# Attention and expert layer on one core: no dummy step before GpSimd's adds, gathers in two lots, and another split of TensorE's first turns

## The edit

It has five edits:

- The dummy step, its memset, its tile and its semaphore are gone. The waits on `yw_s` and `added` stay, now directly in front of the add's transfer.
- The first gathers are 15 and no longer 8: eight as before, then a wait until all 32 shared up-projections are done (`hp`), then seven more.
- A later gather is issued as soon as its buffer is free: tile q (15 or more) goes behind the adds of slot n, where n - 1 is the slot of tile q - 15 (the adds of slot n wait for those of slot n - 1 to have landed).
- `drain()` comes after slots 6, 13 and 20.
- The idle turns at the start are split 16 and 8 in place of 10 and 14.

```diff
-        nop = sb("nop", [P, 1], F32, am)
...
-                for q in range(AHEAD):
+                for q in range(XU):
+                    if q == AHEAD:
+                        pool.wait_ge(s["hp"], G * NF)
                     gather(q)
 
-                nc.gpsimd.memset(nop[:, :], 0.0).then_inc(s["nopped"], 1)
                 last_token = pool.to_reg(B * S - 1)
                 pool.wait_ge(s["outst"], 16 * (G - 1))
                 pool.wait_ge(s["outst_last"], 16)
...
-                        pool.wait_ge(s["nopped"], q + 1)
-                        nc.gpsimd.tensor_tensor(nop[:, :], nop[:, :], nop[:, :], ALU.add).then_inc(s["nopped"], 1)
                         nc.gpsimd.indirect_dma_start(
...
-                    if n % 6 == 5:
+                    if n % 7 == 6:
 
                         nc.gpsimd.drain()
 
-                    for q in range(TILE0[n] + AHEAD, min(TILE0[n + 1] + AHEAD, NBLK)):
-                        gather(q)
+                    for q in range(XU, NBLK):
+                        if SLOT_OF[q - XU] == n - 1:
+                            gather(q)
...
                 pe.wait_ge(s["const"], 2)
-                warm(10)
+                warm(16)
                 turn_context(0)
-                warm(14)
+                warm(8)
                 turn_rows(0)
```

More of the change, by code:

```diff
@@ L233, in xattn_moe_kernel @@
                    ztp z_hi z_lo lg2 l2_s lgt lgc xb2 ws1_in ws2_in ws1_hi ws1_lo ws2_hi ws2_lo hp silu h_hi h_lo_pool h_lo_dve yp half ysum outst outst_last
-                   rexp rdve rpre gates rows_out who_s table_p sorted_s placed ebready b2in we_in0 we_in1 we_ready xsT_p xsT_h xsT_l w1_hi w1_lo w2n_in g1 b1_c hsilu hh_hi_s hh_lo_s g2w p_in0 p_in1 p_hi p_lo p_hi_out p_lo_out g2 yadd yw_s added nopped""".split()
+                   rexp rdve rpre gates rows_out who_s table_p sorted_s placed ebready b2in we_in0 we_in1 we_ready xsT_p xsT_h xsT_l w1_hi w1_lo w2n_in g1 b1_c hsilu hh_hi_s hh_lo_s g2w p_in0 p_in1 p_hi p_lo p_hi_out p_lo_out g2 yadd yw_s added""".split()
         s = {n: sem(n) for n in names}
```

## The program it belongs to

```
x = x + attention(layernorm(x), ctx, ctx, mask)     # 16 heads of 64, 120 context rows for each sequence
x = x + moe(layernorm(x))

logits  = x @ Wg                                    # 8 experts
vals, idx = top_k(softmax(logits), 2)
weights = vals / (sum(vals) + 1e-9)                 # two gates for each row
y   = silu(x @ W1[e] + b1[e]) @ W2[e] + b2[e]       # 1024 hidden columns
out = sum over the two chosen e of weights * y  +  0.1 * (silu(x @ Ws1 + bs1) @ Ws2 + bs2)
```

## Baseline

| what | value |
| --- | --- |
| median of three runs | 633.54 us (632.85 to 639.87) |
| the profiled execution's own time | 632.74 us |
| its span, first to last instruction | 630.7 us |
| PE busy, PEld busy | 605.0 us (96%), 536.5 us (85%) |
| DVE, ACT, POOL busy | 360.8, 372.1, 321.0 us |
| POOL's dummy steps (line 598) | 39, 20.9 us busy |
| POOL's adds into the output (line 599) | 39, 64.9 us busy |
| POOL's gathers (line 576) | 39, 41.5 us busy |

### Profiler output for the unedited kernel

One profiled execution on the slowest core, in us unless ns is written; L12 is line 12 of the kernel. 1 busy time (PEld: TensorE's weight loads), 2 busy tenths in 40 slices (PEclk: granted clock), 3 DMA queues, 4 the chain that ended last, 5 costly groups with the idle time before them and its releaser, 6 DMA issues. The chain is left out here.

```text
span 630.7 us, 13320 instructions
## 1 busy us (share of the span) xinstructions
PE 605.0 (96%) x4711; PEld 536.5 (85%) x4711; DVE 360.8 (57%) x740; ACT 372.1 (59%) x1036; POOL 321.0 (51%) x347
## 2 busy tenths in 40 slices
PE   7999999999999999899999999979998899999996
PEld 6776797779776886698898999979998899999995
DVE  4677526762676355766997435636463556465632
ACT  4778518770677239738338438748574748484741
POOL 4977518874579539636342300344444634454544
PEclk9999999999999999999999999999999999999999
DMA  9401452455335434200434259976969797979442
GB/s 295 132 2 62 136 158 86 140 160 154 108 129 167 151 134 158 78 1 1 138 119 150 87 183 330 360 242 164 357 177 323 180 337 205 338 224 310 106 137 26
DMA packets 57582, 106.35 MB, mean 169 GB/s; under 512 B 8173, under 2 KB 30734, under 8 KB 55598
## 3 DMA queue, kind: packets, MB, share of 16 engines
q1 hardware_dynamic: 42094, 63.44, 31.8%
q10 hardware_dynamic: 7840, 32.30, 13.7%
q0 software_dynamic: 7584, 9.76, 7.9%
HBM read 80.24 MB, written 26.16 MB: 169 GB/s over the span
## 5 line engine op out<-in xcount | busy, mean ns | idle before, releaser
L1107 ACT ACTIVATE pr<-bank_s,nmax 128x120 f32<-128x120 f32 x256 | 88.4, 372 | 42.7 <-DVE nmax L674 42.3
L489 POOL TENSOR_TENSOR pr<-pr,rsum 128x480 f32<-128x480 f32 x64 | 62.7, 988 | 61.5 <-DVE rsum L678 61.0
L1008 DVE TENSOR_TENSOR hh_lo<-hbT,hh_hi 128x512 fp32r<-128x512 f32 x78 | 54.0, 693 | 69.5 <-ACT hh_hi L1237 61.2
L1234 ACT ACTIVATE hbT<-bank_s,b_col 128x256 f32<-128x256 f32 (+1 forms) x120 | 42.6, 421 | 75.0 <-issue 26.2
L598 POOL TENSOR_TENSOR nop<-nop 128x1 f32<-128x1 f32 x39 | 20.9, 535 | 127.4 <-DVE yw L1036 67.6
L599 POOL DMA_INDIRECT out_dram<-yw,xs x39 | 64.9, 1665 | 10.9 <-POOL nop L598 9.2
L576 POOL DMA_INDIRECT xs<-rows_d,sorted_i x39 | 41.5, 1064 | 47.8 <-issue 29.1
L1107 ACT ACTIVATION_READ_ACCUMULATOR pr<-bank_s,nmax 128x1 f32 x256 | 55.6, 217 | 0.0
L1237 ACT ACTIVATE hh_hi<-hbT 128x512 fp32r<-128x512 f32 x78 | 49.3, 632 | 2.5
L1086 ACT ACTIVATE qh<-bank_q,bias_t 128x512 f32<-128x512 f32 x32 | 22.6, 707 | 42.6 <-PE bank_q L306 42.6
L674 DVE TENSOR_REDUCE nmax<-bank_s 128x4 f32<-128x480 f32 x64 | 38.9, 649 | 7.4 <-PE bank_s L1360 6.7
(11 more groups left out here) (370 smaller groups left out, 2146.1 us busy)
## 6 DMA issues: line engine op xcount, KB each, us to landing
praw<-in_L_ffn_W SPq DMA_DIRECT2D x32, 256.0 KB, 2.8
w2s<-zg_hi SPq DMA_DIRECT2D x32, 256.0 KB, 3.5
w2s<-zg_lo SPq DMA_DIRECT2D x32, 256.0 KB, 3.7
aT_hi<-w2s SPq DMA_DIRECT2D x32, 256.0 KB
aT_lo<-w2s SPq DMA_DIRECT2D x32, 256.0 KB
w2n_hi<-w2s ACTq DMA_DIRECT2D x6, 1024.0 KB
w2n_lo<-w2s ACTq DMA_DIRECT2D x6, 1024.0 KB
wq_raw<-in_L_ffn_W ACTq DMA_DIRECT2D x5, 1024.0 KB, 5.8
```

Of the source, the lines that this page charges most:

```text
L489: nc.gpsimd.tensor_tensor(pt, pt, rsum[:, n % 2, h, :].rearrange("p (t a) -> p t a", a=1).broadcast_to([P, GT, SK]), ALU.mult).then_inc(s[ ...
L1008: nc.vector.tensor_tensor(hh_lo[:, n % 2, u, :], hbT[:, i % 4, :], hh_hi[:, n % 2, u, :].bitcast(F32), ALU.subtract).then_inc(s["hh_lo_s"], 1)
L1107: last = nc.scalar.activation(pr[:, n % 2, h, t, :], bank_s[h][:, t * SK:(t + 1) * SK], ACT.Exp, bias=nmax[st], accum_out=ssum[st])
L1234: last = nc.scalar.activation(hbT[:, i % 4, q], bank_u[u][:, q], ACT.Silu, bias=b1_col[:, n % 2, f:f + 1])
```

## A guess before measuring

PE, busy 96% of the span, was taken as the bound. Gathers -8.83, first turns -0.6, dummy step 0 and drains 0 gave -9.4 us against 632.74, so 623.3 us, range 620.8 to 627.8.

## Timing with the edit

Run time went down by 1.4%.

The changed kernel takes 624.08 us in the median of six runs (623.12 to 625.36), beside 633.19 us for the kernel before in six runs of the same measurement (630.41 to 639.87). The ratio is 0.9864, with a 95% interval of 0.9835 to 0.9893: 1.4% shorter, or 8.6 us of 633.19. The two medians lie 9.1 us apart. The profiled execution took 623.21 us, span 621.5. Ratios leave out executions that are more than 1.5% above the fastest of their kernel; medians and ranges have them in.

A forecast was written before the change was run, and what follows sets the result against it.

The forecast's parts named there:

- What bounds it, and the gathers: Expert stage: PE is the bound; earlier gathers remove four stalls for gathered rows and the pieces behind two: -8.83 us.
- one of its signs: Expert stage: PE's idle time between 405 and 600 us would be under 1 us.
- second pieces: PE idle 1.25 and 1.21 us behind two stalls, before wide slots' down-projections; read as register loads that go too.
- the first rival: Expert stage: the second pieces stay, gain 6.37 + 0.6, time 625.8 us; chance 0.15.
- The second lot in the full stretch: Seven gathers at 366 to 376 us, before a stretch of full DMA: cost 0 if weights land within 14 us.
- The slower rival: Second lot holds up expert 0's w2 and the third w1 load: 27 us late, 650 us; chance 0.04.
- The first turns: Kernel head: the 16 and 8 split gets gathered context and rows turned earlier; -0.6 us, bounds 0.35 to 0.9.
- The rule that transposes don't raise the clock: Head: skill's objection that idle turns never speed anything up; first turns worth 0.35 us at most, total 623.6.
- The dummy step: POOL: removal worth nothing in the middle, counts only behind PE's last matmul; taken as 0, range -0.85 to +0.55.
- the other bound: Tail: without the dummy step, transfers start 0.90 us after their semaphore, like the first gather; last add 0.55 us later.
- the lower price: Tail: without the dummy step, the last add starts 0.1 us behind the last result; gain 0.85 us.
- The drains: After slots 6, 13 and 20: cost 0; after slot 20 at most +3.45, from the dearest known drain, 7.66 us.

The follow-up runs named there:

- e1: Kernel before with only the new gathers (15 at the start in two lots, later ones as buffers free): 623.49 us median, ratio 0.9818.
- e5: Kernel before with a gather lead of ten tiles in place of eight, nothing else: 622.82 us median, ratio 0.9868.
- e6: Kernel before, with PE loading a wide slot's two down-projection registers before turning the rows of slot n + 2: 638.72 us, one run.
- e4: Changed kernel with DVE's mask ahead of the two low parts and the bias scaling between them: 622.45 us median, ratio 0.9830.
- e10: Changed kernel with tile 8's gather alone issued late, behind slot 0's adds: 629.65 us median, ratio 0.9966.
- e2: Kernel before with only the idle turns split 16 and 8: 636.24 us median, ratio 0.9993.
- e3: Kernel before with only the dummy step removed: 634.03 us median, ratio 0.9975; 629.39 us profiled.
- e7: Changed kernel with POOL's subtraction for the value weights waiting until DVE has written the first key: 622.25 us median, ratio 0.9799.
- e9: Changed kernel with DVE's query-bias scaling reading the biases from their PSUM bank, not the SBUF copy: 622.09 us median, ratio 0.9823.
- e8: Changed kernel, not altered, run again beside e9 and e4: 624.30 us median, ratio 0.9857.

## Review

### Why the prediction was right, and where it wasn't

- **What bounds it, and the gathers (-8.83).** Right in mechanism and size, though one of its signs was missed: PE's idle time from 405 to 600 us is 1.35, not under 1. All four stalls went, and both second pieces. The last matmul of PE ends at 616.14 in place of 624.57: -8.43, of which +0.4 is the head's. e1 shows this part alone to be enough, e5 that the lead was the whole point, e6 that the second pieces were register loads: the first rival (625.8) falls.
- **The second lot in the full stretch (0).** Right. Its wait is over at 366.30 and it is issued by 375.2. It did push a weight load: ACT waited 0.40 us for the w1 part at 395.8 and DVE wrote the first results at 399.72 in place of 398.56, but PE never noticed. All seven profiles with a second lot have this wait of ACT, from 0.21 (e4) to 1.91 us (e10); the five without one (before, e2, e3, e5, e6) have none. The slower rival did not come.
- **The first turns (-0.6): the step that failed.** PE's part happened as worked out: the pause in front of the context shrank from 1.10 to 0.19 us, rows at 8.84, product of the first query over by 12.9 in place of 13.7, 0.8 earlier. (The lower bound of 0.35 was itself off: six turns at 213 ns and two at the pace of the earlier trace rows from 8.75 on end about 0.5 earlier.) The prediction then said that DVE would hold, and stopped at DVE's low parts. It did not ask what else starts earlier. ACT's high part of the value weights did, and with it POOL's subtraction, from 12.78 to 11.78, while DVE's scaling came only from 12.67 to 11.98. The order of the two turned over, and the scaling took 2.34 us in place of 0.16. Measured: +0.54 at the first scores, +0.52 at 57 us, +0.4 at 315. e2 shows the same alone; e7, e9 and e4 take it away and show what the split is worth without it: first scores at 13.9, 0.7 better than before, as forecast. The Trainium skill had the rule: SBUF — State Buffer, Who interferes with whom, says that DVE in a two-port mode, which a tensor_scalar can enter, contends with GpSimd, and that whichever issues first has the shared ports for its whole instruction while the other is blocked. e9 agrees: 0.16 us from PSUM against 2.35 from SBUF, beside the same 2.5 us of POOL.
- **The rule that transposes don't raise the clock** (the Trainium skill, TensorE: Matmul & The Clock Gate, Part 4: PE-mode transpose). The trace after disagrees as that of before did: four turns take 0.66 us at 8.84, with turns alone ahead of them, where in the earlier trace rows four take 1.06 at the slower pace.
- **The dummy step (0).** Mis-sized. From PE's last matmul to the end of the span it was 630.7 - 624.57 = 6.13 us and is 621.5 - 616.14 = 5.36: -0.77. The row that was taken for the other bound, 0.90 us from semaphore to transfer, doesn't carry over: the add at 611.90 starts 0.28 us behind its result at 611.62. The last add starts 0.49 us behind its result in place of 0.95, which is 0.46 of the gain and not the 0.85 of the lower price: it is held by the add before it (615.39), which had to wait until slot 21's add had landed. The other 0.31 lies behind it: from the end of the last add's instruction to the end of the span 2.98 us passed before and 2.67 after. In the other profiles this stretch is 2.8 to 3.0 us with the dummy step and 2.5 to 2.9 without, so part of it is scatter.
- **The drains (0).** Right at the end: slot 21's add waits for DVE's result, not for the drain. But 7.66 us was too low for the dearest drain: the one after slot 6 kept POOL idle for 10.07 us. Tiles gathered behind it had the lead to bear it.
- **Around the span.** 632.74 - 630.7 = 2.04 us before, 623.21 - 621.5 = 1.71 after: -0.33, in no term. It goes with the dummy step. In every run without the step this time is 1.70 to 1.79 us, and in every run with it whose span is on record 1.99 to 2.12; e3, which differs from the kernel before in nothing else, has 1.70 to 1.79. So the step, priced at 0, was worth about 1.1 us. Why its removal shortens the time outside the span stays open.
- **Sum.** -8.43 - 0.77 - 0.33 = -9.53, against -9.4 forecast. The head's miss of 1 us was paid by the tail and the time around the span, and that is luck.
- **The spread.** The forecast read "a pause does not undo the pace" from one execution with four stalls of 0.63 to 2.80 us at a clock of 1.00. In the profiles of e2, e6 and e10 it does; that changes what the gain is worth in the median, and it was in no rival.

A version that beats both kernels is e9, or e7: 622.1 and 622.3 us in the median, about 2 us below the changed kernel. For e9 against e8, side by side, the ratios to the same runs of before are 0.9823 and 0.9857; their intervals overlap, and it is the head of the profile, 1.35 us, that shows the difference. e5, one number changed in the kernel before, is as short as the changed kernel; e5's lead with e9's head was not tried.

### What to carry to other kernels

When PE is busy for 96% of the span, list its idle pieces and add the ones that follow a stall at once: here two register loads, which cost nothing visible elsewhere, took 1.0 to 1.25 us behind every wait for rows that really stalled at a wide slot. Set a prefetch's lead in time, against the landing time and the longest thing in the issuing queue; here two tiles more did it. A step that is moved earlier takes its neighbours on other engines along: before booking the gain, look for a GpSimd instruction that will now start ahead of a short DVE step from SBUF to SBUF on the path. In this kernel such a step of eight columns took 2.34 us in place of 0.16.

### What the runs showed that I had not expected

**Stalls of a few us can cost as much again in clock.** In e2's profiled execution, whose gathers are those of before, the clock fell at about 414.0 us, at the end of a stall of 2.09 us and ahead of the second piece of 1.03 (windows as above):

```profile
412.00:414.00 2.00, 0.16 (x1) 0.17 (x2) 1.85 (x5) 1.33 (x4) 0.76 (x2) 0.99 0.98 337
414.00:416.00 2.00, 0.97 (x4) 0.58 (x4) 1.06 (x3) 0.60 (x1) 1.84 (x3) 0.50 0.87 211
416.00:418.00 2.00, 2.00 (x12) 2.00 (x11) 0.03 (x1) 0.00 (x0) 1.70 (x2) 0.50 1.04 389
418.00:420.00 2.00, 2.00 (x11) 2.00 (x11) 0.00 (x0) 0.00 (x0) 1.39 (x2) 0.50 1.05 251
420.00:422.00 2.00, 2.00 (x16) 2.00 (x16) 0.70 (x2) 0.00 (x0) 0.00 (x0) 0.80 1.01 281
```

In the profiled execution of before, a stall of 2.19 and a piece of 1.25 at the same place left it at 1.00. So the same stall comes with and without the fall. The clock fell behind two more of e2's stalls (480 and 545 us), and in e6 behind a stall of 1.83 us with no second piece; in e3 it fell behind none, though one was 2.47 us long. Over the 19 runs of before beside e1 the mean clock of a run goes from 0.999 (631.1 us) to 0.985 (640.7 us), and the time from 629.8 to 640.7. All kernels without late gathers (e1, e4, e5, e7, e8, e9 and the changed one) stay within 2.3 us of their fastest and at 0.995 or above, in 4 to 6 runs each, 30 together; all with them (before, e2, e3) spread over 11 to 14 us where ten or more runs were made, and e10 with one late gather over 5.5. That late gathers cause the scatter is shown by e10 and e5; what decides in which execution the clock falls is open. The Trainium skill, TensorE: Matmul & The Clock Gate, HAM oscillation, describes a kernel in which waits for DMA put the array back to half its clock. The rows of e2 and e10 agree that a wait for DMA can do it; the profile of before has the same wait without the fall.
